# Sorting half of the tokens by expert through DRAM in a transformer layer

## The edit

For batches 0 to 3, TensorE counts by two products with triangular and full matrices of ones how many tokens chose each expert and which rank each token has; VectorE makes slot numbers of it, so that every expert's tokens fill whole blocks of 128 slots, 15 blocks at most. GpSimd scatters each token's row (weighted input, residual, token number; 1,028 bytes) to its slot in DRAM, which a blank pattern has filled before. SyncE reads the blocks back in four groups. Each block takes one expert's weights, at a column that a register holds, and GpSimd scatters the finished rows to the output by their token numbers; unused slots carry a number out of bounds. Batches 4 to 7 keep the dense experts. No engine has a loop any longer: every batch is written out, in a new order, with buffers per batch in place of pairs. The biases of q, k and v are folded into weights and into one more product per batch, and GpSimd no longer normalises or adds the bias.

```diff
+BLOCKS = S_TILES + EXPERTS - 1
+GROUPS = (4, 4, 4, 3)
+ROW = 2 * D + 1
...
+            sp.dma_start(slots_dram, blank[:, :].rearrange("p (a c) -> p a c", a=1).broadcast_to([P, BLOCKS, ROW])
+                         ).then_inc(blanked, 16)
+
+            def load_slots(g):
+                if g == 0:
+                    sp.wait_ge(rows_stored, 16 * S_TILES)
+                sp.dma_start(slot_rows[:, blocks_of(g), :], slots_dram[:, blocks_of(g), :]
+                             ).then_inc(slot_rows_in[g], 16)
...
+            def scatter_rows(i):
...
+                pool.wait_ge(rows_done, i + 1)
+                for t in range(BT):
+                    tile = i * BT + t
+                    nc.gpsimd.indirect_dma_start(
+                        out=sorted_rows[:, :], out_offset=bass.IndirectOffsetOnAxis(ap=slot[:, tile:tile + 1], axis=0),
+                        in_=rows[:, tile, :], in_offset=None, bounds_check=BLOCKS * P - 1, oob_is_err=False
+                    ).then_inc(rows_stored, 16)
+
+            def scatter_out(g):
+
+                pool.wait_ge(slot_y_done, g + 1)
+                for j in range(FIRST_OF[g], FIRST_OF[g] + GROUPS[g]):
+                    nc.gpsimd.indirect_dma_start(
+                        out=out_rows, out_offset=bass.IndirectOffsetOnAxis(
+                            ap=slot_rows[:, j, TOKEN].bitcast(I32), axis=0),
+                        in_=slot_y[:, j, :], in_offset=None, bounds_check=BATCHES * SEQ - 1, oob_is_err=False
+                    ).then_inc(slots_stored, 16)
...
+                both = out_bias[:, :].rearrange("p (a d) -> p a d", a=1).broadcast_to([P, BT, D])
+                nc.tensor.matmul(banks[b][:, 0:SEQ].rearrange("p (t d) -> p t d", t=BT), third[:, :], both,
+                                 start=True, stop=False)
...
+            def count(b):
...
+                nc.tensor.matmul(banks[b][:, 0:wide], before[:, :], chosen[:, :, :].rearrange("p t e -> p (t e)"),
+                                 start=True, stop=False)
+                nc.tensor.matmul(banks[b][:, 0:wide], ones_bf[:, :], earlier[:, :, :].rearrange("p t e -> p (t e)"),
+                                 start=False, stop=True).then_inc(counted, 1)
+
+            def load_experts():
+                pe.wait_ge(blocks_ready, 1)
+                pe.wait_ge(down_by_expert_in, 16)
+                return [pe.value_load(gate_at[0:1, j:j + 1], min_val=0, max_val=(EXPERTS - 1) * HIDDEN)
+                        for j in range(BLOCKS)]
+
+            def turn_slots(g, b):
+                pe.wait_ge(slot_rows_in[g], 16)
+                for k in range(GROUPS[g]):
+                    last = nc.tensor.transpose(banks[b][:, cols(k)], slot_rows[:, FIRST_OF[g] + k, XS], ident[:, :])
+                last.then_inc(slots_turned, 1)
+
+            def slot_gate_and_up(g, b, gate_of):
+                pe.wait_ge(slot_xs_t_ready, g + 1)
+                for k in range(GROUPS[g]):
+                    j = FIRST_OF[g] + k
+                    last = nc.tensor.matmul(banks[b][:, cols(k)].rearrange("p (a i) -> p a i", a=2),
+                                            slot_xs_t[:, j, :], gate_up[:, :, bass.ds(gate_of[j], HIDDEN)],
+                                            start=True, stop=True)
+                last.then_inc(slot_gate_up_done, 1)
...
+            def slot_down(g, b, gate_of):
...
+                    last = nc.tensor.matmul(banks[b][:, cols(k)], slot_hid_t[:, j, :],
+                                            down_by_expert[:, bass.ds(2 * gate_of[j], D)], start=True, stop=True)
...
+            count(6)
...
+            gate_of = load_experts()
...
+            down_first(4, 2)
+            gate_and_up(5, 0, 3)
+            gate_and_up(5, 1, 5)
+            down_rest(4, 2)
+            gate_and_up(5, 2, 1)
+            turn_slots(0, 4)
+            turn_slots(1, 6)
...
+            slot_down(3, 0, gate_of)
+            turn_unrouted(6, 2)
...
+            gate_and_up(7, 3, 0)
+            down_last(7, 0, 1, 3)
```

More of the change, by code:

```diff
@@ L28 @@
 BF16 = mybir.dt.bfloat16
+I32 = mybir.dt.int32
 ALU = mybir.AluOpType
@@ L43 @@
 PENALTY = -1e30
-LOOPED = 4
-AHEAD = 2 * BT
-PAIRS = (BATCHES - LOOPED) // 2
 LAST = BATCHES - 1
+SORTED = 4
+DENSE = BATCHES - SORTED
+S_TILES = SORTED * BT
+BLOCKS = S_TILES + EXPERTS - 1
+GROUPS = (4, 4, 4, 3)
+FIRST_OF = [sum(GROUPS[:g]) for g in range(len(GROUPS))]
+ROW = 2 * D + 1
+XS, X_MID, TOKEN = slice(0, D), slice(D, 2 * D), slice(2 * D, ROW)
+NO_TOKEN = 1 << 20
+DEEP = 4
+INVERSES = ((0, 1), (1, 2), (2, 3), (3, 8))
+ON_SCALAR = (4, 5, 6, 7)
 WQ, WK, WV, WOT, BQ, BK, BV = 0, D, 2 * D, 3 * D, 4 * D, 4 * D + 1, 4 * D + 2
@@ L151, in layer_kernel @@
[L151 to L155 removed]
+        var1 = sb("var1", [P, TILES])
+        rstd1 = sb("rstd1", [P, TILES])
@@ new lines, in _ @@
+            inverse_std2(0)
+            inverse_std2(1)
+            inverse_std2(2)
+            count_earlier(0)
+            inverse_std2(3)
+            weigh_rows(0)
+            count_earlier(1)
+            weigh_rows(1)
+            count_earlier(2)
+            weigh_rows(2)
+            count_earlier(3)
+            weigh_rows(3)
+            inverse_std2(4)
+            scatter_rows(0)
+            inverse_std2(5)
+            scatter_rows(1)
+            scatter_rows(2)
+            scatter_rows(3)
@@ L302, in _ @@
+            inverse_std2(6)
+            inverse_std2(7)
+            scatter_out(0)
+            scatter_out(1)
+            scatter_out(2)
+            scatter_out(3)
         @block.scalar
@@ new lines, in normalise1, with keep_xn @@
+            def normalise1(i):
+                act.wait_ge(shift1_done, 1)
+                for t in range(BT):
+                    tile = i * BT + t
+                    last = nc.scalar.activation(xn[:, i, t, :], x_all[:, tile, :], ACT.Identity,
+                                                scale=rstd1[:, tile:tile + 1], bias=shift1[:, tile:tile + 1])
+                last.then_inc(xn_by_scalar, 1)
+            def keep_xn(i, b):
+                act.wait_ge(vector_set, 1)
+                act.wait_ge(xn_turned, i + 1)
+                nc.scalar.activation(xn_t[:, i, :], banks[b][:, 0:SEQ], ACT.Identity, bias=centre[:, 0:1]
+                                     ).then_inc(xn_t_ready, 1)
@@ L356, in keep_probs, with exponents @@
-            def keep_probs(i, p, source=probs_bank):
+            def exponents(i, b):
+                act.wait_ge(max_done, i + 1)
+                if i >= DEEP:
+                    act.wait_ge(probs_turned, i - DEEP + 1)
+                for t in range(BT):
+                    last = nc.scalar.activation(probs[:, i % DEEP, t, :], banks[b][:, cols(t, SEQ)], ACT.Exp,
+                                                bias=neg_max[:, i, t:t + 1], accum_out=row_sum[:, i, t:t + 1])
+                last.then_inc(exp_done, 1)
@@ new lines, in _ @@
+            keep_vo_product(1)
+            keep_q_bias(4)
+            keep_xn(0, 5)
+            keep_q(0, 6)
+            round_weights()
+            keep_vo(0, 7)
+            keep_xn(1, 0)
+            keep_q(1, 2)
+            keep_vo(1, 4)
+            keep_xn(2, 5)
+            exponents(0, 1)
+            keep_q(2, 6)
+            keep_vo(2, 7)
+            exponents(1, 3)
+            keep_probs(0, 0)
+            keep_probs(1, 4)
+            exponents(2, 2)
+            normalise1(4)
@@ new lines, in _ @@
+            keep_xn(3, 6)
+            keep_probs(2, 7)
+            keep_xn(4, 3)
+            keep_vo(3, 0)
+            keep_q(3, 4)
+            normalise1(5)
+            normalise1(6)
+            act.wait_ge(scored, 1)
+            keep_q(4, 6)
+            exponents(3, 5)
+            keep_vo(4, 7)
+            keep_xn(5, 1)
+            keep_xm(0, 4)
+            keep_probs(3, 2)
+            keep_vo(5, 6)
+            exponents(4, 3)
+            tanh_of_top(0)
+            keep_xm(1, 1)
@@ new lines, in _ @@
+            keep_xm(2, 4)
+            act.wait_ge(scored, 2)
+            keep_q(5, 2)
+            keep_probs(4, 6)
+            tanh_of_top(1)
+            keep_xn(6, 0)
+            normalise1(7)
+            tanh_of_top(2)
+            keep_xm(3, 4)
+            keep_xn(7, 2)
+            keep_vo(6, 6)
+            tanh_of_top(3)
+            keep_vo(7, 5)
+            act.wait_ge(scored, 3)
+            keep_q(6, 4)
+            act.wait_ge(scored, 4)
+            keep_q(7, 3)
+            exponents(5, 1)
@@ new lines, in _ @@
+            exponents(6, 2)
+            keep_probs(5, 5)
+            keep_xm(4, 0)
+            keep_probs(6, 4)
+            tanh_of_top(4)
+            weigh_xm(4)
+            keep_unrouted(4, 5)
+            round_xs(4, 0)
+            keep_xm(5, 4)
+            exponents(7, 7)
+            tanh_of_gate(4, 0, 3)
+            tanh_of_gate(4, 1, 1)
+            keep_unrouted(5, 2)
+            keep_probs(7, 5)
+            tanh_of_top(5)
+            tanh_of_gate(4, 2, 4)
+            weigh_xm(5)
@@ new lines, in _ @@
```

(356 more changed lines are left out.)

1181 lines of the change are left out of this document (539 added, 642 removed).

## The computation

```python
def ffn(hidden_states, gate_w, w_gate, w_up, w_down):
    x = hidden_states.reshape(-1, h)
    logits = x @ gate_w.T
    sel = jnp.argmax(logits, axis=-1)
    rw = jax.nn.sigmoid(jnp.max(logits, axis=-1))
    out = jnp.zeros_like(x)
    for e in range(8):
        mask = (sel == e).astype(x.dtype)
        xs = x * (rw * mask)[:, None]
        out = out + (xs @ w_up[e].T) * silu(xs @ w_gate[e].T) @ w_down[e].T
    return out
x = x + attention(layernorm(x))   # q, k, v and output projections with biases, softmax of q k / sqrt(128)
x = x + ffn(layernorm(x))         # x: (8, 256, 128), float32
```

## Where the time went without the edit

| | before |
|---|---|
| time, median of 3 runs | 98.62 us (98.58 to 99.94) |
| profiled execution, time and span | 98.66 us, 96.9 us |
| TensorE busy | 86.4 us (89%) |
| VectorE busy | 72.0 us (74%) |
| ScalarE busy | 52.7 us (54%) |
| GpSimd busy | 31.3 us (32%) |
| mean granted TensorE clock | 0.982 |

### One profiled run, no edit

The page is one execution under the profiler, slowest core; times in us unless marked ns, Lnnn a source line. Parts: engine busy times, 40 slices in busy tenths (PEclk is TensorE's granted clock), DMA queues, the critical chain, the costliest instruction groups (busy, mean ns, idle before and its releaser), DMA issues.

```text
span 96.9 us, 2135 instructions
## 1 busy us (share of the span) xinstructions
PE 86.4 (89%) x658; PEld 79.9 (83%) x658; DVE 72.0 (74%) x295; ACT 52.7 (54%) x159; POOL 31.3 (32%) x58
## 2 busy tenths in 40 slices
PE   3957999379889999999999999999998998998990
PEld 3946988268568999989998999899997987998980
DVE  3077988995986696769686958795789997759860
ACT  0512668325876589358926891789264534363400
POOL 2048379928072900280037004700530430000000
PEclk9996699999999999999999999999999999999999
DMA  2997000000000000010001000100020001001003
GB/s 27 308 342 192 0 0 3 0 0 7 0 0 0 0 3 0 7 54 0 3 0 54 0 0 0 54 0 0 0 60 1 0 3 54 0 3 58 0 7 101
DMA packets 5226, 3.25 MB, mean 34 GB/s; under 512 B 353, under 2 KB 4962, under 8 KB 5218
## 3 DMA queue, kind: packets, MB, share of 16 engines
q1 hardware_dynamic: 4784, 2.36, 8.6%
q10 hardware_dynamic: 434, 0.79, 2.8%
HBM read 2.10 MB, written 1.05 MB: 33 GB/s over the span
## 4 chain that ended last, share of the span: by engine, by line
PE 60%; DVE 13%; ACT 4%; issue 2%
PE down_bank L859 10%; PE attn_bank L810 4%; PE turn_bank L771 4%; PE score_bank L793 4%; PE gate_up_even L850 3%; PE gate_up_even L851 3%; PE gate_up_even L852 3%; PE probs_bank L786 2%; PE probs_bank L802 2%; PE query_bank L780 2%; PE gate_up_odd L850 2%; PE gate_up_odd L851 2%; PE gate_up_odd L852 2%; PE gate_up_even L848 2%; PE attn_bank L821 1%
## 5 line engine op out<-in xcount | busy, mean ns | idle before, releaser
L859 PE MATMUL down_bank<-down_w,hid_t 128*128 128x128 f32 x112 | 17.1, 278 | 0.3 <-DVE hid_t L607 0.3
L859 PEld LDWEIGHTS down_bank<-down_w,hid_t 128*128 128x128 f32 x112 | 14.6, 191 | 0.7 <-issue 0.5
L232 POOL TENSOR_TENSOR var<-mv,eps 128x2 f32<-128x2 f32 x8 | 1.6, 194 | 37.9 <-DVE mv L553 37.9
L596 DVE TENSOR_TENSOR xs_lo<-turn_bank,xs_hi 128x256 fp32r<-128x256 f32 x8 | 3.4, 424 | 6.9 <-ACT xs_hi L384 6.8
L850 PE MATMUL gate_up_even<-xs_hi,gate_up_lo 128*128 128x256 f32 x24 | 7.7, 323 | 0.0
L390 ACT ACTIVATE tanh_g<-gate_up_even 128x256 f32<-128x256 f32 x12 | 4.6, 384 | 5.3 <-PE gate_up_even L852 4.2
L373 ACT ACTIVATE xs<-xm,route_w 128x128 f32<-128x128 f32 x16 | 5.5, 396 | 3.3 <-DVE route_w L592 3.3
L603 DVE SCALAR_TENSOR_TENSOR silu<-tanh_g,gate_up_even 128x256 f32<-128x256 f32 x12 | 5.0, 413 | 2.9 <-ACT tanh_g L390 2.9
L851 PE MATMUL gate_up_even<-xs_lo,gate_up_hi 128*128 128x256 f32 x24 | 6.7, 281 | 0.0
L852 PE MATMUL gate_up_even<-xs_hi,gate_up_hi 128*128 128x256 f32 x24 | 6.7, 281 | 0.0
L363 ACT ACTIVATE xm_t<-turn_bank 128x256 f32<-128x256 f32 x8 | 3.1, 384 | 6.4 <-PE turn_bank L771 6.4
(11 more groups left out here) (209 smaller groups left out, 286.8 us busy)
## 6 DMA issues: line engine op xcount, KB each, us to landing
out_x<-y_all SPq DMA_DIRECT2D x8, 128.0 KB, 1.8
x_all<-in_x SPq DMA_DIRECT2D x1, 768.0 KB, 8.0
gate_up<-in_gate_up_t ACTq DMA_DIRECT2D x1, 512.0 KB, 7.2
attn_sb<-in_attn_w ACTq DMA_DIRECT2D x1, 257.5 KB, 3.7
x_all<-in_x SPq DMA_DIRECT2D x1, 256.0 KB, 4.4
down_w<-in_down_t SPq DMA_DIRECT2D x1, 256.0 KB, 8.1
bo_row<-in_bo ACTq DMA_DIRECT2D x1, 0.5 KB
router_w<-in_router_t ACTq DMA_DIRECT2D x1, 4.0 KB, 7.1
```

Of the source, the lines that this page charges most:

```text
L859: last = nc.tensor.matmul(target[:, cols(t)], hid_t[:, p, c, cols(t)], down_w[:, c, :], start=(c == 0), stop=(c == CHUNKS - 1))
```

## Forecast, written ahead of the run

The prediction took TensorE as the limit, busy 86.4 of 96.9 us, and the new path as latency on GpSimd. 98.6 - 22 + 10 + 2.5 + 2.5 gave 91.6; it predicted 91.5 us, 86 to 99 in 8 of 10 cases.

## Timing with the edit

Run time went up by 6.4%.

The changed kernel takes 105.23 us (median of 4, 104.31 to 105.82) against 98.60 us: the recorded ratio is 1.0636, with a 95% interval of 1.0565 to 1.0707 (the two medians alone give 1.067). The change made the kernel slower.

The account below looks back on a forecast made before the run.

Parts of the forecast that it names:

- 22 us of dense experts: TensorE, batches 0 to 3: all dense expert work, 5.6 us per batch, goes from the path, 22 us.
- the count, the bias product and the register loads: New TensorE work beside the blocks: the value bias product, count and block-number register loads add an estimated 2 to 3 us.
- the trip of the rows through DRAM: Between sort and blocks: GpSimd's eight row scatters to DRAM, 10 us, hide behind dense batches 4 and 5.
- New idle time of 2 to 3 us: Around the scatters: DRAM scatters and 15 output scatters (18 us) hide behind dense batches, leaving perhaps 2 to 3 us idle.
- the price of an indirect transfer: GpSimd's scatters: 1.2 us each, estimated between a GpSimd pass of 0.61 us and a store's landing of 1.8 us.
- the way to the slow side: GpSimd: transfers of 2 us each, 46 us for 23, delay output scatters, about 104 us; slower by over 2%: 0.17.
- the price of the blocks: TensorE, replacing dense experts of batches 0 to 3: 15 blocks of 0.66 us each, 10 us in all.
- The sum of TensorE's busy time: Whole kernel: TensorE's total busy time, 86.4 us before, falls by about 9 us.

## Afterwards

### Why the prediction was wrong

The prediction was 91.5 us, a gain of 7 us, from a TensorE that loses 22 us of dense experts, takes on 10 us of blocks and hides nearly all new waits. The measured time was 105.23 us, slower than before by 6.6 us. Two things account for most of the 13.7 us between: a stall of TensorE in the middle (9.5 us) and a late start (2 to 4 us).

- **Main cause: TensorE stands still between the sort and the blocks.** Two steps of the prediction failed here. It put the count, the bias product and the register loads together at 2 to 3 us; and it let the trip of the rows through DRAM, priced at 10 us of scatters, hide behind dense batches 4 and 5.
  - The loads: the 15 loads of the block numbers begin one per 0.69 us (47.7 to 57.4 us) on TensorE's own queue, ahead of those batches in program order. TensorE idles for 8.9 us and then works at a granted clock of 0.53, the 1.2 GHz level, until 64 us.
  - The trip: eight scatters of 1.27 us, 2.5 us until the last has landed, and a reload whose four parts land 4 to 7 us after their issue. With one load instead of 15, some 22 us pass from the block numbers (45.4 us) to the last rows (67.7 us), while TensorE's work in between, without stall or scatters, fills only 15.0 us. So the cover was too short even without the loads.
  - Both delays fall into the same stretch, and each hides the other. By the fastest executions, with the output bias on its old queue, the kernel took 100.3 us; with one load instead of 15 as well, 98.5 us; with the scatters into DRAM left out and blank rows read back instead, 99.7 us; with both edits, 92.0 us. From the block numbers to the first output scatter either edit alone gains 2.1 us or less, both 9.7 us. That pair is shown as the cause. In the kernel as it stands the loads are what TensorE waits for; the rows have landed some 4 us before it comes to them.
  - The half clock behind the loads is the small part: with the scatters left out, 15 loads instead of one cost 7.6 us ahead of the dense work and 1.8 us in it, at a clock of 0.50 instead of 1.00 for its first 5.8 us.
- The Trainium skill, "DMA: Bandwidth & Descriptors", section "Latency and other measured facts", states a floor of about 600 ns for a `tensor_load`. The trace agrees in the pace alone: one began per 0.69 us, while the record of a load is shorter, 0.29 to 0.51 us, and register arithmetic of 0.15 us and an assertion of 0.02 us follow it.
- **A step that was missing: the start.** The prediction read nothing of the output bias, whose load the change moved behind x on SyncE's queue. TensorE waited 2.9 us for these 0.5 KB, the product began at 8.84 us, and the granted clock was then 0.55 until 12.4 us. With the bias back on ScalarE's queue the product began at 5.74 us, the block numbers were there at 43.5 instead of 47.4 us, and the kernel took 100.34 us, 4.9 us less. Part of that is luck of the execution: in three other profiled runs with the bias moved the numbers stood at 45.2 to 45.5 us, so the start is put at 2 to 4 us.
- **In the sum: the end.** New idle time of 2 to 3 us was allowed for, and the end alone used it up. The 15 output scatters overhang TensorE's last work: without them the kernel took 102.5 us, 2.7 us less. Where they are kept, 21.1 to 21.3 us pass from the first of them to the end of the span, so whatever delays the blocks delays the end.
- **Right: the price of an indirect transfer.** 1.2 us was estimated and 1.27 us measured, so the way to the slow side that was named, 2 us each and 104 us in all, did not happen. That the measured time lies close to 104 us is luck; it got there by the stall and the late start.
- **Right: the price of the blocks.** They fill TensorE from 72.0 to 83.5 us, and of that 1.4 us are turns and logits of batches 6 and 7: 10.1 us, with 10 forecast. The sum of TensorE's busy time fell by 6.0 us instead of 9; in the kernel with the bias moved, one load and no scatters into DRAM, which had no such stretch at half clock behind the loads, it fell by 7.4 us.

With the stall and the late start both taken out, the kernel took 92.2 us, near the forecast. Against the kernel after, the two profiled executions differ by 12.0 us: 2.2 us until the block numbers stand, 9.5 us from there to the first output scatter, and 0.2 us behind it. But that kernel does not sort, and a complete kernel in which the loads stand behind the dense batches was not run.

### What to carry to other kernels

A register load stands in the instruction stream of the engine that uses it. Fifteen of them were a pause of 9 us here for everything behind them, so they are to be priced like work, made few, and put where the engine would wait anyway. When new latency is to be hidden behind other work, check in program order that this work can be issued during it, and that it lasts as long as the whole trip: here 15 us of work stood against 22 us from block numbers to the last rows. When the removal of one stall gains little, look for a second one beside it before the first is acquitted.

### What the runs showed of the hardware that was not expected

- A scatter whose row numbers were all out of bounds held GpSimd as long as one that moved its rows: 0.97 us with 0.30 us of issue, in the kernel that read back blank rows.
- A load of 0.5 KB issued at 2.2 us behind 1 MB on the same queue was waited for until 8.8 us; from the other queue, issued at 1.2 us behind 257.5 KB, its product could begin at 5.7 us.
